# Second attention: the next unit's first two score products are issued earlier, and ScalarE writes one copy of each projection instead of two

## The diff under test

Two things. (1) On TensorE the first two score products of unit u + 1 are issued inside unit u, the first after the value products, the second after the fourth maximum product, and no longer at the start of unit u + 1. (2) ScalarE writes only the high half of each projection. GpSimd multiplies it by minus one in the slot that becomes the low part and by zero elsewhere (q_minus, k_minus), and VectorE adds projection (from PSUM), bias and that product. Before, ScalarE wrote the full value too and VectorE did multiply and add from SBUF. Waits that protected the PSUM banks by ScalarE's copies now wait for VectorE's.

```diff
@@ TensorE: q1_proj, kv1_proj, rows1
-                    pe.wait_ge(s["q1_split"], 2)
+                    pe.wait_ge(s["q1_slots"], 1)
...
-                    pe.wait_ge(s["k1_split"], 2 * y)
+                    pe.wait_ge(s["k1_slots"], y)
...
-                    pe.wait_ge(s["q1_split"], 2 * (z + 2))
+                    pe.wait_ge(s["q1_slots"], z + 2)
@@ TensorE: unit1(u)
-                if now:
-                    scores1(u, 0)
-                    scores1(u, 1)
+                soon = 0 <= u + 1 < UNITS1
...
                 if now:
                     scores1(u, 4)
                     pv1(u)
+                if soon and now:
+                    scores1(u + 1, 0)
                 if ahead:
                     max1(z, 3)
+                if soon:
+                    if not now:
+                        scores1(u + 1, 0)
+                    scores1(u + 1, 1)
                 if now and extra_of(u) is not None:
                     if next_one:
-                        pe.wait_ge(s["k1_split"], 2 * y + 2)
+                        pe.wait_ge(s["k1_slots"], y + 1)
@@ ScalarE
             def q1_split(y):
                 act.wait_ge(s["q1_proj"], y + 1)
                 if y > 0:
-                    act.wait_ge(s["q1_slots"], y)
-                for o in (q_full, q_high.bitcast(F32R)):
-                    af(o, ps[:, QB, :], ACT.Identity, bias=b_slots[:, 0, y % GH:y % GH + 1]).then_inc(s["q1_split"], 1)
+                    act.wait_ge(s["q1_minus"], y)
+                af(q_high.bitcast(F32R), ps[:, QB, :], ACT.Identity, bias=b_slots[:, 0, y % GH:y % GH + 1]).then_inc(s["q1_split"], 1)
...
@@ VectorE
             def q1_slots(y):
-                dve.wait_ge(s["q1_split"], 2 * y + 2)
+                dve.wait_ge(s["q1_minus"], y + 1)
                 if y >= GH:
                     dve.wait_ge(s["s1"], (G1 + 1) * (y - GH + 1))
-                stt(q_slots[:, y % GH, :], q_high, low_slots[:, 0:1], q_full, ALU.mult, ALU.add).then_inc(s["q1_slots"], 1)
+                stt(q_slots[:, y % GH, :], ps[:, QB, :], b_slots[:, 0, y % GH:y % GH + 1], q_minus, ALU.add, ALU.add).then_inc(s["q1_slots"], 1)
...
@@ GpSimd
+            def take_high(y):
+                pool.wait_ge(s["q1_split"], y + 1)
+                if y > 0:
+                    pool.wait_ge(s["q1_slots"], y)
+                g.tensor_scalar(q_minus, q_high, low_slots[:, 0:1], None, ALU.mult).then_inc(s["q1_minus"], 1)
+                pool.wait_ge(s["k1_split"], y + 1)
+                if y > 0:
+                    pool.wait_ge(s["k1_slots"], y)
+                g.tensor_scalar(k_minus, k_high, low_slots[:, 1:2], None, ALU.mult).then_inc(s["k1_minus"], 1)
...
             for y in range(GH, UNITS1):
+                take_high(y)
                 spread(y)
```

More of the change, by code:

```diff
@@ L219, in build @@
         vt = carve(2, GH, D)
-        q_full = carve(S)
+        q_minus = carve(S)
         q_high = carve(S)
-        k_full = carve(C)
+        k_minus = carve(C)
         k_high = carve(C)
@@ L271, in build @@
             wT_tr wT_done wb_done hw_done up_done x2_done second_loaded b_slots_done ctx1_ready
-            q1_proj q1_split q1_slots kv1_proj k1_split k1_slots k1_diag v1_zero v1_dve v1_pool
+            q1_proj q1_split q1_slots kv1_proj k1_split q1_minus k1_minus k1_slots k1_diag v1_zero v1_dve v1_pool
             max1 max1_taken rows1 q1_max s1 s1_taken pv1 o1_copied turned o_scaled backed oT_copied wo1 x3_done
@@ L917, in k1_split @@
                 if y > 0:
-                    act.wait_ge(s["k1_slots"], y)
-                for o in (k_full, k_high.bitcast(F32R)):
-                    af(o, ps[:, KB, 0:C], ACT.Identity, bias=b_slots[:, 1, y % GH:y % GH + 1]).then_inc(s["k1_split"], 1)
+                    act.wait_ge(s["k1_minus"], y)
+                af(k_high.bitcast(F32R), ps[:, KB, 0:C], ACT.Identity, bias=b_slots[:, 1, y % GH:y % GH + 1]).then_inc(s["k1_split"], 1)
             def exps1(u, j):
@@ L1271, in q1_slots @@
             def q1_slots(y):
-                dve.wait_ge(s["q1_split"], 2 * y + 2)
+                dve.wait_ge(s["q1_minus"], y + 1)
                 if y >= GH:
                     dve.wait_ge(s["s1"], (G1 + 1) * (y - GH + 1))
-                stt(q_slots[:, y % GH, :], q_high, low_slots[:, 0:1], q_full, ALU.mult, ALU.add).then_inc(s["q1_slots"], 1)
+                stt(q_slots[:, y % GH, :], ps[:, QB, :], b_slots[:, 0, y % GH:y % GH + 1], q_minus, ALU.add, ALU.add).then_inc(s["q1_slots"], 1)
             def k1_slots(y):
-                dve.wait_ge(s["k1_split"], 2 * y + 2)
+                dve.wait_ge(s["k1_minus"], y + 1)
                 if y > 0:
                     dve.wait_ge(s["k1_diag"], 2 * y)
-                stt(k_slots.bitcast(F32R), k_high, low_slots[:, 1:2], k_full, ALU.mult, ALU.add).then_inc(s["k1_slots"], 1)
+                stt(k_slots.bitcast(F32R), ps[:, KB, 0:C], b_slots[:, 1, y % GH:y % GH + 1], k_minus, ALU.add, ALU.add).then_inc(s["k1_slots"], 1)
             def v1_spread(b):
-                dve.wait_ge(s["k1_split"], 2 * GH * b + 2)
+                dve.wait_ge(s["k1_split"], GH * b + 1)
                 if b > 1:
```

## The program it belongs to

```python
x = x + L0_xattn(ctx, layernorm(x))      # 16 heads of 64
x = x + L0_ffn(layernorm(x))             # 8 adapters, top 2
# third block: 16 heads of 8, query from x, key and value from the context
Q = split_heads(query @ Wq + bq); K = split_heads(key @ Wk + bk); V = split_heads(value @ Wv + bv)
scores = einsum('bhqd,bhkd->bhqk', Q, K) / sqrt(8)
scores = where(mask == 0, -1e9, scores)
x = x + merge_heads(einsum('bhqk,bhkd->bhqd', softmax(scores), V)) @ Wo + bo
x = x + L1_ffn(layernorm(x))             # 8 experts, top 2
```

## Baseline

| | before |
|---|---|
| median of 3 (lowest to highest) | 1153.68 us (1153.35 to 1156.19) |
| profiled execution: time, span | 1156.39 us, 1154.6 us |
| busy: PE, DVE, ACT, POOL | 93%, 58%, 51%, 15% |
| 800 to 890 us: PE busy of each 30 us | 25.8, 26.5, 24.8 |
| 800 to 890 us: ACT busy of each 30 us | 21.5, 20.3, 18.9 |
| 800 to 890 us: DVE busy of each 30 us | 19.1, 19.8, 20.1 |
| granted TensorE clock, 800 to 890 / 890 to 920 us | 1.00 / 0.70 |
| one exponential of 512 columns (L928) | 782 ns |
| one maximum over 616 columns (L1297) | 804 ns |
| a projection's copy, 512 / 154 columns (L913, L920) | about 690 / 410 ns |
| GpSimd cast / subtract of 512 columns (L1430, L1434) | 618 / 1093 ns |

### Its profile

How to read it: one execution, slowest core, us unless ns; L and a number is a source line. 1 busy time by engine, 2 the same in 40 slices (tenths; PEclk the granted TensorE clock), 3 DMA queues, 4 the chain that set the end, 5 groups by cost and what they waited for, 6 DMA issues and landing times.

```text
span 1154.6 us, 18380 instructions
## 1 busy us (share of the span) xinstructions
PE 1075.7 (93%) x6720; PEld 733.1 (63%) x6720; DVE 667.5 (58%) x1413; ACT 587.0 (51%) x1186; POOL 177.9 (15%) x515
## 2 busy tenths in 40 slices
PE   1899999999999999999999998968888699999998
PEld 1566666676666666666766656644454478888887
DVE  5656665656656566666556647556665465444443
ACT  0456666656666556666566643146766332222222
POOL 4321211112111112111111100024222000000000
PEclk9999999999999999999999997579999699999999
DMA  6000000000000000000000002000000000000001
GB/s 151 1 1 1 1 1 1 2 1 1 1 1 1 1 1 1 1 1 2 1 1 1 1 1 63 1 0 1 1 1 1 1 1 20 19 19 19 19 20 37
DMA packets 22752, 11.49 MB, mean 10 GB/s; under 512 B 7841, under 2 KB 22289, under 8 KB 22673
## 3 DMA queue, kind: packets, MB, share of 16 engines
q1 hardware_dynamic: 19553, 8.86, 3.0%
q10 hardware_dynamic: 3120, 1.57, 0.5%
HBM read 9.38 MB, written 1.05 MB: 9 GB/s over the span
## 4 chain that ended last, share of the span: by engine, by line
PE 86%; DVE 7%; ACT 4%; issue 2%; DMA 1%; POOL 0%; SPq 0%; ACTq 0%; DVEq 0%
PE ps L512 16%; PE ps L473 12%; PE ps L486 11%; PE ps L784 7%; PE ps L494 4%; PE ps L776 4%; PE ps L778 4%; PE ps L777 4%; PE ps L415 3%; PE ps L416 2%; PE ps L417 2%; PE ps L452 2%; ACT pT L928 2%; ACT pT L913 1%; PE ps L675 1%
## 5 line engine op out<-in xcount | busy, mean ns | idle before, releaser
L1137 DVE TENSOR_REDUCE nmax<-ps 128x1 f32<-128x666 f32 x256 | 206.0, 846 | 95.1 <-PE ps L473 95.1
L841 ACT ACTIVATE prob<-ps,nmax 128x666 f32<-128x666 f32 x256 | 207.4, 820 | 11.5 <-DVE nmax L1137 11.5
L512 PE MATMUL ps<-pT,v 128*64 128x512 f32 x768 | 192.4, 609 | 0.7 <-DVE big L1156 0.7
L486 PEld LDWEIGHTS ps<-consts,prob 128*128 128x128 f32 x1024 | 110.6, 142 | 107.5 <-ACT prob L841 67.3
L1150 DVE COPY pT<-ps 128x512 f32<-128x512 f32 x128 | 88.5, 692 | 149.9 <-PE ps L486 149.9
L473 PE MATMUL ps<-qk 64*128 64x334 f32 x1536 | 155.9, 334 | 1.2 <-issue 0.8
L857 ACT COPY pT<-ps 128x512 f32<-128x512 f32 x128 | 75.0, 586 | 155.7 <-PE ps L496 155.7
L486 PE MATMUL ps<-consts,prob 128*128 128x128 f32 x1024 | 141.9, 281 | 4.5 <-DVE v L1124 4.3
L473 PEld LDWEIGHTS ps<-qk 64*128 64x128 f32 x1536 | 119.7, 189 | 36.5 <-issue 27.0
L1443 POOL COPY prob_tail<-prob 128x26 f32<-128x26 f32 x256 | 53.1, 207 | 402.0 <-ACT prob L841 402.0
L1001 ACT ACTIVATE pT<-ps 128x512 f32<-128x512 f32 x64 | 38.3, 598 | 132.3 <-PE ps L778 125.8
(11 more groups left out here) (199 smaller groups left out, 1558.7 us busy)
## 6 DMA issues: line engine op xcount, KB each, us to landing
v<-in_L_ffn_w_dram SPq DMA_DIRECT2D x8, 176.0 KB, 2.3
v<-in_L_ffn_v_dram SPq DMA_DIRECT2D x8, 176.0 KB, 2.3
big<-in_L_xattn_Wkv_dram ACTq DMA_DIRECT2D x2, 512.0 KB, 9.3
v<-in_L_ffn_w_dram SPq DMA_DIRECT2D x16, 64.0 KB, 2.2
out_dram<-big SPq DMA_DIRECT2D x4, 256.0 KB, 2.3
x<-in_x_dram SPq DMA_DIRECT2D x1, 768.0 KB, 9.8
big<-in_L_xattn_Wq_dram ACTq DMA_DIRECT2D x1, 512.0 KB, 5.7
wo<-in_L_xattn_Wo_dram SPq DMA_DIRECT2D x1, 512.0 KB
```

The costliest lines, as they stand in the source:

```text
L486: last = tr(ps[:, T0 + h, k * P:(k + 1) * P], prob[:, t % 3, h, k * P:(k + 1) * P], ident)
L512: last = mm(ps[DH0 * h:DH0 * h + DH0, PVB, :], v0[:, u // VP % 2, k, P * (u % VP) + DH0 * h:P * (u % VP) + DH0 * h + DH0], pT[:, u % 2, i, ...
L841: af(prob[:, t % 3, h, :].rearrange("p (c k) -> p c k", c=2), scores_view(h), ACT.Exp, bias=nmax[:, t % 3, h:h + 1], accum_out=den[:, t % ...
L1137: rd(nmax[:, t % 3, h:h + 1], scores_view(h), AX.XY, ALU.max, negate=True).then_inc(s["m_done"], 1)
```

## On the chip

Run time went up by 1.0%.

The changed kernel takes 1166.48 us (median of 4 runs, 1162.14 to 1168.62) against 1153.66 us before: a ratio of 1.0104, 95% interval 1.0085 to 1.0123. It is slower by about 1%; faster had been forecast. The profiled executions are the longest of each four: 1156.39 us before, 1168.62 us after.

A forecast was written before the change was run, and what follows sets the result against it. The prediction took a second chain, through the GpSimd multiply, to bound a unit at 8.25 us, no gain over 12 units. At the end 5 us, less 1, 1 and 0.4, gave 2.6 us: 1151 us, range 1145.5 to 1156.5.

The forecast's parts named there:

- a second chain: Second attention loop: copy, GpSimd multiply, VectorE add, third maximum, TensorE's work; a unit takes 7.1 us plus the multiply, about 0.2 for extras.
- The price of the multiply: GpSimd multiply of the query in each second-attention unit: estimated at 0.95 us, giving 8.25 us a unit.
- The case named for slower: GpSimd multiply takes 1.4 us, the loop lengthens 0.45 us in each of 12 units, kernel 1157.5 us; slower 0.19.
- TensorE's part of the loop: Second attention, from the fourth maximum product to the third score product: about 3.9 us of TensorE work.
- the prediction's 8.25 us: Forecast length of a steady second-attention unit with the multiply at 0.95 us; no gain over 12 units.
- The gain at the end: Last second-attention intervals, where projections have run out: fall from 7.3 to about 5.3 us, in all 5 us.
- The first units: Start of the second attention: a loss of about 1 us set against the gain.
- the fifth unit's multiply: Second attention: GpSimd's four additions to x hold up this multiply, a loss of 1 us.

## Afterwards

### Why the prediction was wrong

The kernel became 1% slower (1153.66 to 1166.48 us), where a gain of 2.6 us had been forecast. The main cause is the GpSimd multiply of the 512 query columns, 1.57 us, which stands in the loop that sets the length of a unit. With the multiply replaced by a copy of the same size (0.62 us, the low part left out) the kernel took 1149.92 us; with the splitting of the projections alone, the old order kept, it took 1169.13; with the new order alone 1153.13. The step of the prediction that failed is the price of that multiply, put at 0.95 us.

Point by point:

- *Which loop sets the time.* The prediction said that taking a copy off ScalarE would not shorten a unit, because a second chain lay close behind: copy, GpSimd multiply, VectorE add, third maximum, then TensorE's work up to the next score product. That held. It is the loop in the trace after, 9.06 us long: query copy 0.78, multiply 1.60, VectorE's addition 0.67, third maximum 0.85, TensorE's work up to the exponential 4.48, exponential 0.68, each from start to start. It followed the duration of the multiply one for one: 0.95 us less of multiply gave 0.98 us less of unit.
- *The price of the multiply: the step that failed.* It had been put at 0.95 us, between a cast of 512 columns (0.62) and a two-input subtract (1.09). Measured: 1.57 us for 512 columns and 0.68 us for 154, so 2.5 ns a column against 0.85 ns for the copy (0.62 and 0.32 us). The one multiply in the profile before, 128 columns in 0.575 us, had said as much: GpSimd's subtract of 154 columns took 0.486 us there, so the multiply was dearer than the subtract at a smaller width. To put it below the subtract at 512 columns was against the row. The error was 0.62 us a unit, 7.4 us over 12 units. The case named for slower, a multiply of 1.4 us and a kernel of 1157.5 us, had the right mechanism and fell short in size too; by the prediction's own terms (a gain of 2.6 us, less 12 times 0.45) it adds up to 1156.5 us.
- *TensorE's part of the loop: mis-sized.* From the fourth maximum product to the exponential ahead of the next query copy it had been taken as 3.9 us, without a source. Measured the same way it is 4.25 us in the trace of before (812.37 to 816.62), 4.24 with the splitting alone and 4.48 in the changed kernel. Both early products had stood in the time that TensorE waits for VectorE to add the row maxima to the queries (0.69 us), so taking them out of it saved nothing. On the kernel before each then costs 0.22 to 0.23 us: units without result copies took 7.99, 8.22 and 8.45 us with none, one and two products moved and no other change. In the changed kernel only the second costs (8.81 to 9.05 us), for the first falls into the wait for the third maximum. Over all units the prediction's 8.25 us became 9.25: 0.62 of it is the multiply, TensorE's part brings 0.58 more, and the other terms had been taken about 0.2 us too long.
- *The gain at the end: it failed.* 5 us had been expected in the last three intervals; 0.3 us came (21.65 to 21.40). One of the three still carries a multiply, and it grew from 6.91 to 8.34 us, as it did with the splitting alone (8.33). For the other two the granted clock has to be read first. The windows are from one unit's value products to the next: before (units 13 to 14, 14 to 15), then after (the same), then 14 to 15 with the splitting alone.

```profile
884.45:891.83 7.38, 5.07 (x27) 2.31 (x26) 3.33 (x11) 4.71 (x8) 0.77 (x1) 0.99 0.00 0
891.83:899.19 7.36, 6.00 (x20) 2.40 (x21) 1.94 (x10) 3.48 (x6) 0.00 (x0) 0.77 0.00 0
```

```profile
900.29:908.47 8.18, 6.36 (x27) 2.92 (x27) 3.33 (x11) 4.82 (x8) 1.00 (x1) 0.79 0.00 0
908.47:913.35 4.88, 4.06 (x20) 1.79 (x21) 1.95 (x10) 3.56 (x6) 0.00 (x0) 1.00 0.00 0
```

```profile
904.49:910.29 5.80, 4.45 (x19) 1.79 (x20) 1.94 (x10) 3.47 (x6) 0.00 (x0) 1.00 0.00 0
```

  In both kernels a spell at 1.2 GHz falls here, before into the last interval and after into the one ahead of it; a unit's eight value products took 1.93 us in it and 1.06 us outside. So most of the step from 7.36 to 4.88 us is the clock: at the full level and in the old order (the splitting alone) the last interval takes 5.80 us, and the new order takes 0.9 us off that. The interval ahead of it takes 7.38 us before and 6.61 with the order alone, at a clock of 0.99 and 1.00, a gain of 0.8 us where 2 had been forecast. In all, the three intervals took 1.4 us less with the order alone (20.29).

  What holds the middle one back: the early product feeds one exponential, and then ScalarE comes to the copy of a finished result, which waits for the last value product of the unit before. In the changed kernel:

```profile
904.14 1.02 PE L682 MATMUL ps<-pT 104*128 104x512 f32 x2
...
905.20 0.59 ACT L940 COPY pT<-ps 128x512 f32<-128x512 f32 x1 [1.38 <-PE ps L682]
905.68 0.59 ACT L946 COPY pT<-ps 128x512 f32<-128x512 f32 x1
906.16 2.16 ACT L930 ACTIVATE pT<-ps,mcol 128x512 f32<-128x512 f32 x3
```

  ScalarE idles 1.38 us ahead of the copy (L940) with a second score product ready since 903.9. The last interval has no such copy.
- *The first units.* 1 us had been set aside for them. From the first query copy to unit 0's value products it was 3.1 us more (27.5 to 30.6), and 0.3 us less than before with the copy in place of the multiply, so it is the multiply once more; the three query multiplies there account for about 2.9 of the 3.4 us between these two kernels (an estimate, 3 times 0.95). The interval with the fifth unit's multiply, which stands behind GpSimd's four additions to x, took 10.88 us where 8.94 had been; about 0.9 us of that is beyond the usual lengthening, as forecast.
- *Not forecast.* Behind the second attention 2 us came back in the profile, with a higher granted clock in the routing stage (0.76 for 0.66 over 35 us). The profiles of all kernels with the first product early show them. Why the clock differs is open, and one execution of each kernel does not show that the order is the reason.

The Trainium skill, page "GPSIMD Engine Reference", section "Elementwise — side-by-side cycle accounting", gives about 1.8 cycles an element as the best case of a loop (769 ns for 512 elements) and about 2.6 for an operation with two inputs. By the second figure 512 columns would take, as an estimate from that page with its 1.2 GHz, 1.1 us. The trace agrees for the subtract of two tiles (1.09 us). It does not agree for this operation: a multiply by a column of factors, with one input tile, took 1.57 us, more than either. The copy took 0.62 us, less than either.

### What to carry to other kernels

Work that leaves a busy engine for an idle one can lengthen the loop by its time on the new engine, and an engine with 15% busy time says nothing of that. Here the query's multiply stood in the loop and cost its full length, and the key's, on the same engine, cost nothing. So before moving an operation, write down the loop that it will stand in, and price the operation from a row of the same operation on the same engine, scaled up in width, not from a neighbouring kind. An order change should be read for what the moved instruction was hiding: an instruction in a wait is free where it stands, and free in its new place only if a wait of the loop stands there too. Work issued early helps only as far as the first in-order wait of its consumer. And before a long interval is booked as waiting that can be saved, read its granted clock: the last interval of before took 7.36 us at 0.77 and, in the same order of TensorE's work, 5.80 us at 1.00.

### What the runs showed of the hardware

- GpSimd's multiply of f32 by a column of factors, SBUF to SBUF: 0.68 us for 154 columns and 1.57 us for 512, all 16 of 512 columns within 1561 to 1657 ns; back to back, the next operation started 1.54 us behind one of them. A copy of the same sizes: 0.32 and 0.62 us. The kind of the operation mattered more than the number of its input tiles: the subtract of two tiles of 512 columns took 1.09 us.
- VectorE's fused operation took the same time with PSUM as an input as with two SBUF inputs: 0.75 us and 0.77 us for 512 columns.
- At the lower granted clock (0.50) 16 routing products took 3.58 us, at the full one 2.04 us; eight value products took 1.93 and 1.06 us.
- Executions of one kernel differ in mean granted clock and in time: the kernel before took 1150.43 to 1156.34 us with 0.957 to 0.966.
